# Gathered value blocks moved through DRAM by unit, and weights composed ahead of the mixing, in a four-layer conditional kernel

**Trace summary.** The page is one execution under the profiler, slowest core; times in us unless marked ns, Lnnn a source line. Parts: engine busy times, 40 slices in busy tenths (PEclk is TensorE's granted clock), DMA queues, the critical chain, the costliest instruction groups (busy, mean ns, idle before and its releaser), DMA issues.

```text
span 202.2 us, 3950 instructions
## 1 busy us (share of the span) xinstructions
PE 125.5 (62%) x1400; PEld 94.0 (46%) x1400; DVE 72.7 (36%) x307; ACT 88.2 (44%) x244; POOL 67.9 (34%) x83
## 2 busy tenths in 40 slices
PE   0229899994039830086689700070399999999883
PEld 0129759961037320084557500050167777677571
DVE  0794445556501775002444410000033435335211
ACT  2130392737565740045979700050027567656410
POOL 4577433170067714100025000680017425224300
PEclk9999999999556996559999975555579999999999
DMA  4937999999993692994333333444777887750000
GB/s 124 313 33 218 243 177 164 138 349 245 169 195 117 176 234 61 208 150 105 66 61 65 64 61 57 100 121 118 226 242 246 255 244 200 227 164 18 29 29 26
DMA packets 25675, 30.51 MB, mean 151 GB/s; under 512 B 6585, under 2 KB 23741, under 8 KB 24398
## 3 DMA queue, kind: packets, MB, share of 16 engines
q1 hardware_dynamic: 22392, 17.96, 34.1%
q0 software_dynamic: 2848, 11.77, 28.3%
q10 hardware_dynamic: 416, 0.54, 0.8%
HBM read 26.91 MB, written 4.03 MB: 153 GB/s over the span
## 4 chain that ended last, share of the span: by engine, by line
DMA 29%; SPq 25%; PE 21%; issue 10%; POOL 8%; DVE 4%; ACT 1%; POOLq 1%; DVEq 0%
DMA vt_m<-in_L_cond_v_blocks,tab_i 17%; SPq L377 13%; SPq L376 10%; DMA blkp<-wr_rows,patch_i 5%; PE bank L1067 4%; PE bank L1128 4%; PE bank L1115 3%; DMA wr_rows<-kvn_m,row_i 3%; POOL wr_rows L499 3%; PE bank L1079 3%; DMA lens_i<-in_itok_B 2%; POOL tab_i L442 2%; PE bank L1123 2%; PE bank L1102 2%; DMA blkp<-in_L_cond_W 1%
## 5 line engine op out<-in xcount | busy, mean ns | idle before, releaser
L522 POOL TENSOR_TENSOR xin_m<-xin_m,ri 128x704 f32<-128x704 f32 x16 | 21.8, 1361 | 62.2 <-DVE ri L925 62.2
L680 ACT ACTIVATE xin_m<-kvn_m,nb 128x176 f32<-128x176 f32 x64 | 27.5, 435 | 5.6 <-DVE nb L933 5.6
L690 ACT COPY x_m<-bank 128x512 f32<-128x512 f32 x16 | 9.4, 589 | 44.5 <-PE bank L1079 44.5
L1067 PE MATMUL bank<-kt_m,natQ 32*64 32x176 f32 x256 | 20.7, 331 | 4.0 <-DVE nb L933 2.7
L1079 PE MATMUL bank<-cst,xin_m 128*128 128x128 f32 x64 | 11.0, 299 | 16.8 <-POOL xin_m L522 16.6
L933 DVE CUSTOM_DVE_ANT_0 kvn_m<-bank,mask 128x176 f32<-128x176 f32 x64 | 17.5, 329 | 3.6 <-PE bank L1067 3.6
L942 DVE TENSOR_TENSOR wq_m<-bank,blkp 128x256 f32<-128x256 f32 x8 | 3.4, 425 | 42.8 <-PE bank L1128 42.8
L1017 PE MATMUL bank<-wq_m,x_m 128*128 128x256 f32 x32 | 10.2, 482 | 12.4 <-ACT x_m L605 11.1
L1067 PEld LDWEIGHTS bank<-kt_m,natQ 32*64 32x64 f32 x256 | 12.6, 136 | 10.7 <-DVE nb L933 5.3
L1048 PE MATMUL bank<-cst,blkp 121*128 121x121 f32 (+1 forms) x48 | 7.3, 317 | 15.9 <-DMA blkp<-wr_rows,patch_i 15.5
L1079 PEld LDWEIGHTS bank<-cst,xin_m 128*128 128x128 f32 x64 | 7.6, 150 | 19.7 <-POOL xin_m L522 17.8
(11 more groups left out here) (192 smaller groups left out, 274.6 us busy)
## 6 DMA issues: line engine op xcount, KB each, us to landing
blkp<-in_L_cond_W SPq DMA_DIRECT2D x32, 256.0 KB, 3.4
vm_m<-blkp SPq DMA_DIRECT2D x32, 64.0 KB
wr_rows<-blkp SPq DMA_DIRECT2D x1, 1536.0 KB, 16.2
mask<-mask_rows SPq DMA_DIRECT2D x4, 352.0 KB
xin_m<-in_x SPq DMA_DIRECT2D x2, 512.0 KB
out<-wq_m SPq DMA_DIRECT2D x8, 128.0 KB, 3.1
vt_m<-blkp SPq DMA_DIRECT2D x32, 24.0 KB
mask_rows<-m SPq DMA_DIRECT2D x4, 88.0 KB
```

Of the source, the lines that this page charges most:

```text
L522: pool.tensor_tensor(e_, e_, ri[:, p % 2, :].unsqueeze(2).broadcast_to([P, 4, KEYS]), ALU.mult).then_inc(s_pn, 1)
L680: act.activation(pr_seq(n % 2, u, j), S[:, n % 2, u, j, :], ACT.Exp, bias=nb[:, n % 2, 2 * u + j:2 * u + j + 1], scale=-1.0, accum_out=rs[ ...
L1067: i_ = mm(bank[2 + i % 3][GS * T * k:GS * T * k + GS * T, j * KEYS:(j + 1) * KEYS], QT[h, b // B4, b % B4, :], KT[h, b, :], start=True, st ...
```

**Old kernel.**

| | before |
|---|---|
| median of 3 runs | 203.7 us (203.66 to 204.32) |
| profiled execution, own time | 204.03 us |
| its span | 202.2 us |
| PE busy | 125.5 us (62%) |
| VectorE (DVE) busy | 72.7 us (36%) |
| ScalarE (ACT) busy | 88.2 us (44%) |
| GpSimd (POOL) busy | 67.9 us (34%) |
| DMA | 25675 packets, 30.51 MB, mean 151 GB/s |
| chain that ended last | DMA 29%, SyncE's queue (SPq) 25%, PE 21%, issue 10%, POOL 8% |

**Task.**

```python
x = x + einsum('bct,bcd->bdt', x, W0[cond])                    # layer 0: mixes the tokens of a sequence
x = x + x @ W.T + ((x @ A[a].T) @ Bm[a].T) * s[a]              # layer 1: LoRA, adapter a of each sequence
# layer 2: paged attention, 8 query heads on 4 key/value heads of 32
q, k, v = x @ Wq.T, x @ Wk.T, x @ Wv.T                         # q, k normalised and rotated
blk = take_along_axis(block_tables, pos // 16)
k_blocks = k_blocks.at[blk, :, pos % 16, :].set(k)             # the new rows go into the pool of blocks,
v_blocks = v_blocks.at[blk, :, pos % 16, :].set(v)             # which sequences share
k_all, v_all = k_blocks[block_tables], v_blocks[block_tables]
p = softmax(where(in window of 128, q @ k_all * SCALE, -inf))
x = x + (p @ v_all) @ Wo.T
x = x + x @ W3[e] + b3[e]                                      # layer 3: expert e of each sequence
```

**Patch.** Six things change together.

- Gathers and patches of a unit cover 128 partitions, not 121 or 110, and `raw` buffers are placed elsewhere; the third unit's gathers wait for the first unit's permutations.
- Values go by unit: one transfer from `blkp[u]` to `v_rows[u]` in DRAM, four back into `Vm` and `Vt`, 15 in all, with the first experts' weights between them in SyncE's queue. They were 64 transfers within SBUF.
- The memset of `vt_m` stands ahead of the writers' row arithmetic, and no longer behind the second unit's permutations.
- On TensorE and ScalarE the K, V and LoRA weights are composed and turned ahead of the mixing; the loads of x stand behind those of the LoRA weights, and VectorE's index arithmetic for the writers behind the angles.
- The distances of the masks lie in the buffer of q, not of x2, so that x2 needs no wait for the masks and q does.
- The scores of a pair are written under one semaphore, the two units of heads in turn.

The diff, cut to its core:

```diff
@@ buffers
+        v_rows = nc.dram_tensor("v_rows", [NU, P * BLOCK, KV], F32).ap()
-        dist = x2_m[:, 0:NT * KEYS].rearrange("p (n r) -> p n r", n=NT)
+        dist = qn_m[:, KC * D:KC * D + NT * KEYS].rearrange("p (n r) -> p n r", n=NT)
-        raw = {(NU, 0): vm_m[:, 0:RAW], (NU, 1): vm_m[:, RAW:2 * RAW], (0, 0): kt_m[:, 0:RAW], (0, 1): kt_m[:, RAW:2 * RAW],
-               (1, 0): vt_m[:, 0:RAW], (1, 1): vt_m[:, RAW:2 * RAW], (2, 0): vm_m[:, 0:RAW], (2, 1): vm_m[:, RAW:2 * RAW]}
+        raw = {(NU, 0): vt_m[:, 0:RAW], (NU, 1): vt_m[:, RAW:2 * RAW], (0, 0): vm_m[:, 0:RAW], (0, 1): vm_m[:, RAW:2 * RAW],
+               (1, 0): kt_m[:, 0:RAW], (1, 1): kt_m[:, RAW:2 * RAW], (2, 0): vm_m[:, 0:RAW], (2, 1): vm_m[:, RAW:2 * RAW]}
...
@@ SyncE
-            sp.wait_ge(s_vz, 1)
-            for i in ((NU, 0), (NU, 1), (2, 0), (2, 1)):
-                sp.wait_ge(s_perm[i], 1)
-            for b in range(B):
-                u = UNIT_OF[b]
-                q = WB * (b - SEQS[0] * u)
-                if q == 0:
-                    sp.wait_ge(s_patch[u], 16)
-                main, tail, lo = (q + BT_, q, KB) if b % 2 else (q, q + BP, 0)
-                sp.dma_start(Vm[:, b, :], by_o[u][main:main + BP, :, 1, :]).then_inc(s_v[b // B4], 16)
-                sp.dma_start(Vt[lo:lo + KB, b // 2, b % 2, :], by_o[u][tail:tail + BT_, :, 1, :]).then_inc(s_v[b // B4], 16)
...
-                        moved(sp, u)
+                        sp.wait_ge(s_vo[u], 16)
...
-            for b in range(NE):
+            def values_out(u):
+                sp.wait_ge(s_patch[u], 16)
+                sp.dma_start(v_rows[u].rearrange("(p o) c -> p o c", o=BLOCK), by_o[u][:, :, 1, :]).then_inc(s_vo[u], 16)
+
+            def values_back(u):
+                sp.wait_ge(s_vo[u], 16)
+                if u == 0:
+                    sp.wait_ge(s_vz, 1)
+                    for i in ((2, 0), (2, 1)):
+                        sp.wait_ge(s_perm[i], 1)
+                b0, b1 = SEQS[0] * u, SEQS[0] * u + SEQS[u]
+                src = v_rows[u][0:PU[u] * BLOCK, :].rearrange("(b r) c -> r b c", r=KEYS)
+                for i in range(2):
+                    b = b0 + (b0 + i) % 2
+                    main, tail, lo = (KB, 0, KB) if i else (0, P, 0)
+                    sp.dma_start(Vm[:, b:b1:2, :], src[main:main + P, b - b0::2, :]).then_inc(s_v[u], 16)
+                    sp.dma_start(Vt[lo:lo + KB, b // 2:(b1 - 1 - i) // 2 + 1, i, :], src[tail:tail + KB, b - b0::2, :]).then_inc(s_v[u], 16)
+
+            values_out(0)
+            values_back(0)
+            values_out(1)
+            for b in range(4):
+                expert(b)
+            values_back(1)
+            values_out(2)
+            for b in range(4, 8):
+                expert(b)
+            values_back(2)
+            for b in range(8, NE):
                 expert(b)
@@ GpSimd
-                n = PU[u] if u < NU else NWI
+                n = P if u < NU else NWI
                 pool.indirect_dma_start(out=tab_i[0:n, u:u + 1], out_offset=None, in_=table_1,
...
             for kv in range(2):
                 pool.wait_ge(s_perm[NU, kv], 1)
+            pool.memset(vt_m[:, :], 0.0).then_inc(s_vz, 1)
+            for kv in range(2):
+                pool.wait_ge(s_perm[0, kv], 1)
                 load_blocks((2, kv))
...
-            for i in ((1, 0), (1, 1)):
-                pool.wait_ge(s_perm[i], 1)
-            pool.memset(vt_m[:, :], 0.0).then_inc(s_vz, 1)
...
-                pool.indirect_dma_start(out=blkp[u][0:PU[u], :], out_offset=None, in_=wr_blocks,
-                                        in_offset=bass.IndirectOffsetOnAxis(ap=patch_i[0:PU[u], u:u + 1], axis=0),
+                pool.indirect_dma_start(out=blkp[u][:, :], out_offset=None, in_=wr_blocks,
+                                        in_offset=bass.IndirectOffsetOnAxis(ap=patch_i[:, u:u + 1], axis=0),
@@ TensorE
-                for u in range(2):
-                    i = 2 * p + u
-                    if i >= 3:
-                        pe.wait_ge(s_mx, 2 * (i - 2))
-                    for j in range(2):
-                        b = 2 * p + j
+                if p:
+                    pe.wait_ge(s_mx, 4 * p - 2)
+                for j in range(2):
+                    b = 2 * p + j
+                    for u in range(2):
                         for k in range(2):
...
-                    i_.then_inc(s_sc, 1)
+                i_.then_inc(s_sc, 1)
...
-                pe.wait_ge(s_v[p // 2], 16 * 2 * B4)
+                pe.wait_ge(s_v[UNIT_OF[2 * p]], 64)
+                pe.wait_ge(s_v[UNIT_OF[2 * p + 1]], 64)
...
             turn_square(0, nat, 2).then_inc(s_kvT, 1)
+            pe.wait_ge(s_w1i, KC)
+            pe.wait_ge(s_kvTk, 1)
+            for dc in range(KC):
+                for oc in range(KC):
+                    mm(bank[1][:, dc * D:(dc + 1) * D], nat[:, oc, 0, dc * P:(dc + 1) * P], WkvT[:, oc, :], start=(oc == 0), stop=(oc == KC - 1))
+            turn_square(0, nat, 0).then_inc(s_w1T, 1)
...
+            mix_down(0)
             mix_down(1)
```

More of the change, by code:

```diff
@@ L285, in program @@
         s_vz = sem("v_tails_zeroed")
-        s_v = [sem(f"v_moved{g}") for g in range(NT)]
+        s_vo, s_v = [sem(f"values_out{u}") for u in range(NU)], [sem(f"values_back{u}") for u in range(NU)]
         s_kt, s_ktk = sem("k_turned"), sem("k_turned_kept")
@@ L309, in permutation @@
                 raw[i][0:n, :].rearrange("p (g o d) -> p g o d", g=G, o=BLOCK)
+        MIX_DVE, MIX_ACT = ((0, 0), (0, 1), (0, 2), (1, 0), (1, 1)), ((0, 3), (1, 2), (1, 3))
         KT_BANK = (3, 4, 0, 7)
@@ L322, in program @@
         out_rows = out.rearrange("b t d -> (b t) d").rearrange("(n p) d -> n p d", p=P)
-        def moved(engine, u):
-            for g in range(SEQS[0] * u // B4, (SEQS[0] * u + SEQS[u] - 1) // B4 + 1):
-                engine.wait_ge(s_v[g], 16 * 2 * B4)
         block = ctx.enter_context(nc.Block())
@@ L514, in bias @@
                     pool.wait_ge(s_kt, 8)
-                    moved(pool, 1)
+                    pool.wait_ge(s_vo[1], 16)
                 pool.indirect_dma_start(out=be[:, n, :], out_offset=None, in_=b3,
@@ L539, in _ @@
             act.copy(WkvT, square(0)).then_inc(s_kvTk, 1)
[L540 to L545, removed]
+            act.wait_ge(s_w1T, 1)
+            act.copy(W1T, square(0)).then_inc(s_w1Tk, 1)
             act.wait_ge(s_aT, 1)
             act.copy(AT[:, :, :], bank[3][:, 0:D].rearrange("p (c o) -> p c o", c=KC)).then_inc(s_aTk, 1)
+            act.copy(BT[:, :], bank[3][:, D:2 * D]).then_inc(s_aTk, 1)
             act.wait_ge(s_cmp, 1)
@@ L550, in _ @@
             act.copy(BKV[:, :], bank[2][:, 0:D]).then_inc(s_cmpk, 1)
+            act.wait_ge(s_mixz, 1)
+            act.wait_ge(s_mixt, 1)
+            for h, q in MIX_ACT:
+                dst, src = mix_part(h, q)
+                act.copy(dst, src).then_inc(s_mixA, 1)
             def keep_x1(h):
@@ L580, in keep_qn @@
                 act.wait_ge(s_qp, t + 1)
+                if t == 0:
+                    act.wait_ge(s_m4, 1)
                 b_ = bank[Q_BANK[t]][:, :].rearrange("p (j c) -> p j c", j=2)
@@ L613, in keep_kt, with distance @@
                          bank[KT_BANK[c % 4]][:, :].rearrange("p (o j) -> p j o", o=4)[:, 0:PU[u], :]).then_inc(s_ktk, 1)
+            def distance(n):
+                act.activation(dist[:, n, :], C("iota"), ACT.Square, bias=mid[:, n:n + 1]).then_inc(s_dist, 1)
             keep_x1(0)
+            keep_x1(1)
             act.wait_ge(s_qT, 1)
@@ L632, in _ @@
             keep_k(0)
+            act.wait_ge(s_ids, 16)
+            act.copy(idf[:, :], ids_i[:, :]).then_inc(s_idf, 1)
             root_k(0)
+            permute((0, 1))
             act.wait_ge(s_mid, 1)
-            for n in range(4):
-                act.activation(dist[:, n, :], C("iota"), ACT.Square, bias=mid[:, n:n + 1]).then_inc(s_dist, 1)
+            for n in range(3):
+                distance(n)
             keep_k(1)
-            permute((0, 1))
             root_k(1)
             keep_v(0)
-            for n in range(4, NT):
-                act.activation(dist[:, n, :], C("iota"), ACT.Square, bias=mid[:, n:n + 1]).then_inc(s_dist, 1)
             permute((1, 0))
             keep_v(1)
+            for n in range(3, NT):
+                distance(n)
             permute((1, 1))
@@ L661, in _ @@
                 if c == 0:
-                    act.wait_ge(s_perm[0, 1], 1)
+                    act.wait_ge(s_perm[1, 0], 1)
+                    act.wait_ge(s_perm[1, 1], 1)
                 keep_kt(c)
@@ L736, in _ @@
             dve.sem_inc(s_len, 1)
+            dve.wait_ge(s_w1, 16)
+            dve.wait_ge(s_cst, 16)
+            for oc in range(KC):
+                w_ = nat[:, oc, 0, oc * P:(oc + 1) * P]
+                tt(w_, w_, ident, ALU.add).then_inc(s_w1i, 1)
+            dve.wait_ge(s_mixg, 16)
+            step(ts(mixg[:, 0:T * T:T + 1], mixg[:, 0:T * T:T + 1], 1.0, None, ALU.add))
```

(93 more changed lines are left out.)

25 lines of the change are left out of this document (5 added, 20 removed).

**Outcome.** The kernel now needs 21.0% less time.

| | before | after |
|---|---|---|
| median | 204.01 us (4 runs, 203.66 to 205.33) | 161.59 us (4 runs, 159.99 to 162.30) |
| ratio | | 0.790 (95% interval 0.783 to 0.797) |
| profiled execution, own time | 204.03 us | 161.36 us |
| its span | 202.2 us | 159.6 us |
| PE busy | 62% of the span | 73% |

The kernel became 42 us shorter. The forecast was 175 us, with 167 to 183 us as its range: the direction was right, and the gain was larger than the range allowed.

What follows compares the result with a forecast made beforehand. From 87 us the kernel was taken to be bound by SyncE's queue: 203.7 - 25 (wait) - 4 (earlier scatter) - 2 (scores) + 2 (stalls) = 174.7, said as 175 us, range 167 to 183.

Steps and rivals of the forecast that it cites:

- The wait behind SyncE's queue: Between 117 and 146 us, 64 value transfers hold back expert weights; 24 to 26 us of waiting goes, 25 us in the sum.
- The traffic of the round trip: From 87 us, values cross twice, about 6 MB at 177 GB/s in some 34 us; with sixteen experts, done by 135 us.
- The 2 us of stalls: About when the third group asks for its experts, around 135 us: 2 us added for waiting on value and expert traffic.
- 128 partitions as a cost of 2 us: In the gathers ahead of the first scatter: extra rows cost 2 us, already taken off the 4 us gained there.
- The memset and GpSimd's earlier scatter: At GpSimd's scatter at 62.44 us: memset moved forward, no wait for the last gather; about 4 us earlier after extra rows.
- The scores: In the score loop: scores of four row groups in turn overlap better on a TensorE 95% busy, 2 us gained.

**Why the gain was larger than forecast.**

The time fell from 204.0 to 161.6 us, 42 us, where 29 us were forecast. Two causes make nearly all of it, each shown alone on the kernel before: values moved in 15 transfers instead of 64 took it to 175.6 us (28 us less), and gathers of 128 partitions instead of 121 and 110 took it to 193.1 us (10.4 us less). Together they gave 166.2 us. The order of weights and loads ahead of the mixing gave most of what is left.

**The wait behind SyncE's queue: right.** The forecast said that the 64 issues hold back the expert weights, that 24 to 26 us of waiting lie between 117 and 146 us, and that this goes. (The landing at 145 us that it names is that of the fourth expert, the last that the first group of sequences needs.) From the first patched unit to the end, the change took 26.4 us away (115.3 to 88.8 us), and the values alone 25.1 us. That the number of transfers is the main cause was shown by sending the values back from DRAM in 64 transfers again: 184.1 us, 21 to 23 us lost over the same path, with an issue every 0.47 us in the chain.

**The traffic of the round trip: right in outcome, wrong in its rate, in both directions.** The forecast took 177 GB/s for the values, some 6 us for a unit's way out. In the kernel after the first one took 10.8 us, in the last 3 of them at a DMA share of 0.11, so it was not the summed rate of the 16 engines that held it; why it ends so slowly is open. Behind it, from 82 to 107 us, values and experts together moved 260 to 282 GB/s, far above the 177 taken. The 2 us of stalls reckoned for this traffic cannot be told apart: the loop's one wait for a DMA that the trace shows there is for the expert biases, 4.2 us before the first result, and a version without this wait came to 160.5 us, not measurably less.

**128 partitions as a cost of 2 us: this step failed.** The forecast charged the extra rows of the gathers with 2 us and gave no reason for the size; that the count could change the rate was not considered. Only the bytes grew by as little as that. In 28 to 40 us the DMA share was 1.01 with 121 rows and with 128, at 155 GB/s and, with nothing but the count changed, at 424 GB/s. In place of +2 us the term measured -10.4 us, and this miss of 12 us is nearly the whole distance between 175 and 161.6 us. What counts is how the count divides, not how large it is: with 127 partitions in the kernel after it took 242.2 us, against 164.3 us for the kernel that differs from it by the 128 rows in the gathers alone, with a DMA share of 0.25 for four gathers in flight and 0.13 for two, so one engine of 16 for each. How many engines a gather of 121 rows has, no view shows.

**The memset and GpSimd's earlier scatter: did not happen as said.** The forecast had the first scatter of new rows 6 us earlier by the memset's new place (4 us after the 2 us for the extra rows). On top of rows and values that place gave nothing (166.25 and 166.20 us): the last scatter was issued 4.4 us earlier and landed at the same 67.5 us. The first patched unit came 16.2 us earlier in the whole change (forecast: 4); 10.7 us of these came with the 128 rows alone, and 2.2 us go when the order of weights is undone. The rest of the 16.2 us is not settled.

**The scores: no gain, 2 us were forecast.** The matmuls overlap better, as assumed: they are busy for 15.1 us in place of 20.7 us. But the matmuls then wait for VectorE: the idle time before them went from 4.0 to 10.7 us, 9.9 us of it behind VectorE's maxima, and the loop takes 8.18 us for a group of four sequences, 8.09 us with the old order in an otherwise equal kernel. The Trainium skill (TensorEngine Tiling (Array Packing), section "Key Properties") says that different tiles can load weights and multiply in parallel. By that page, the trace agrees for the busy time, and the rate of the loop shows that this was not its limit.

**The order of weights and loads: a term that the forecast left out.** Undoing it in the kernel after gave 164.4 us. Without the executions that lie over 1.5% above the fastest of their kernel, that is 164.0 us against 160.2 us for the kernel after in the same runs, so 3.8 us, and the intervals of their ratios do not touch; by the plain medians (164.4 and 162.85 us) it is 1.6 us. The place of the masks' distances is worth up to 3 us, less surely, because the kernel after was not run beside that version.

**What to carry to other kernels.**

A DMA share near 1 says that the engines have packets, not that they move bytes at their rate: read the GB/s beside it, and where it is low with large rows, look at how the partition count divides before counting bytes (128, 121 and 127 were tried here). Padding the gathers from 121 and 110 to 128 rows moved 0.5 MB more and saved 10 us. Where many small transfers stand in one queue ahead of something large, multiply their number by the issue time in the queue's rows and compare with what the consumer can still do without them; here it was mainly the number of transfers, not the path, that set the time.

**What the runs showed of the hardware.**

- A gather of 127 partitions is carried by one of the 16 DMA engines: share 0.25 and 105 GB/s with four in flight, 0.13 and 54 GB/s with two, so 26 to 27 GB/s for each. Its rows of 8 KB also go in about 15 more packets each (13,936 packets in the queue against 2,720), and GpSimd is busy for 2.5 to 3.1 us with the issue of one, against 0.9 to 1.2 us with 128 partitions.
- Stores from SBUF feel the count too, though less: the values' way out to DRAM with 121, 121 and 110 partitions instead of 128 gave 164.3 us (ratio 0.806, 0.802 to 0.811, against 0.790), with fewer bytes. The first one took 11.9 us from issue to landing, and 10.8 us with 128.
- An issue of a direct transfer on SyncE took mostly 0.63 to 0.76 us for the moves within SBUF, and 0.35 to 0.43 us with some 0.05 us between them for the small loads from DRAM.
- A share of 1.01 with 121 rows moved 155 GB/s in one kernel and 257 GB/s in another in the same window, and 424 GB/s with 128 rows. Which engines were slow, and why, no view shows.
